# Reordering two VectorE operations in an attention and FFN kernel on eight cores: x1's sum and the shared product's add

### What is the reference?

```python
# x: [16, 2048, 1024] float32; 16 heads of 64, 2 key/value heads, a window of 256 keys
x = layernorm(x + attention(x) @ Wo + bo)       # "x1"
# FFN: complex product, the two halves of x1 are its real and imaginary parts
x_real, x_imag = split(x, 2)                    # 512 columns each
out_real = x_real @ W_real.T - x_imag @ W_imag.T + bias_real
out_imag = x_real @ W_imag.T + x_imag @ W_real.T + bias_imag
return layernorm(x + concatenate([out_real, out_imag]))
# attention(x): q, k, v = x @ W + b; softmax(q . k over the window) @ v
```

### What does the change do?

In stages 4 to 27 `x_sum` moves from the head of VectorE's stage to behind `x1_norm`. The add of the shared product, `f_residual3(r, True)`, moves from behind the second mask to ahead of it. No operation is added or removed, and no other engine's program changes.

```diff
             for s in range(NT):
                 p, o, r1, r = s - 1, s - 2, s - 3, s - 4
                 g, j = s // 4, s % 4
-                if 0 <= r < K3:
-                    x_sum(r)
                 if s == Q_END:
                     f_stats(r - 1, 0)
                     f_stats(r - 1, 1)
@@
                     else:
+                        x_sum(r)
                         if r >= 1:
                             f_stats(r - 1, 0)
                             f_stats(r - 1, 1)
                         f_residual3(r, False)
+                        f_residual3(r, True)
                         masked(s, 1)
-                        f_residual3(r, True)
                         o_residual(o, 0)
                         o_stats(o, 0)
                         v_out((g + 1) * 4 + j, 1)
```

### Where does the old version spend its time?

One profiled execution on the slowest core, in us unless ns is written; L12 is line 12 of the kernel. 1 busy time (PEld: TensorE's weight loads), 2 busy tenths in 40 slices (PEclk: granted clock), 3 DMA queues, 4 the chain that ended last, 5 costly groups with the idle time before them and its releaser, 6 DMA issues.

```text
span 505.9 us, 11362 instructions; the slowest of 8 cores (497.6 to 505.9 us)
## 1 busy us (share of the span) xinstructions
PE 464.8 (92%) x3832; PEld 218.4 (43%) x3832; DVE 390.4 (77%) x621; ACT 315.1 (62%) x396; POOL 169.2 (33%) x118
## 2 busy tenths in 40 slices
PE   0599998999999999999999999999999999899994
PEld 0454444444444444444444444444444444444542
DVE  0084568688887888788888888788887888999986
ACT  0125866566666677666676776666766766877633
POOL 8100223333233233332332333322332333333360
PEclk9999999999999999999999999999999999999998
DMA  6999954536654565556555665555544445476333
GB/s 64 164 171 169 257 130 106 105 85 145 146 121 107 130 145 117 123 138 147 121 128 109 144 125 119 139 142 123 120 106 116 124 126 86 115 167 177 86 84 125
DMA packets 82808, 65.15 MB, mean 129 GB/s; under 512 B 67776, under 2 KB 68288, under 8 KB 82752
## 3 DMA queue, kind: packets, MB, share of 16 engines
q1 hardware_dynamic: 75984, 51.17, 38.4%
q0 software_dynamic: 6768, 13.26, 20.2%
HBM read 44.63 MB, written 16.78 MB: 121 GB/s over the span
## 4 chain that ended last, share of the span: by engine, by line
PE 63%; DVE 18%; issue 10%; ACT 4%; DMA 3%; DVEq 1%; POOL 1%; ACTq 0%; POOLq 0%
PE pW L500 18%; PE pW L421 13%; PE pW L486 13%; PE pS L431 6%; DVE st L783 5%; PE pW L452 5%; DVE xr L778 4%; DVE attn L768 4%; DMA XT<-xt 3%; PE pW L411 3%; ACT EX L636 3%; PE pW L406 2%; DVE xb L778 2%; DVE Rrec L763 1%; DVE x L860 1%
## 5 line engine op out<-in xcount | busy, mean ns | idle before, releaser
L636 ACT ACTIVATE EX<-pS,shift 128x2048 bf16<-128x2048 f32 x96 | 188.6, 1965 | 63.5 <-PE pS L431 63.5
L369 POOL TENSOR_TENSOR xb<-x,beta_b 128x1024 f32<-128x1024 bf16 x32 | 68.3, 2135 | 205.6 <-DVE x L860 196.2
L421 PE MATMUL pW<-XT,wq_sb 128*128 128x512 bf16 x512 | 121.2, 382 | 0.0
L500 PE MATMUL pW<-wo_sb,attnT 128*128 128x512 bf16 x496 | 116.6, 379 | 1.2
L377 POOL TENSOR_TENSOR xr<-xr,bo_b 128x1024 f32<-128x1024 f32 x32 | 75.5, 2361 | 90.1 <-DVE EX L755 90.1
L623 ACT ACTIVATE QT<-pW,bq_sb 128x512 bf16<-128x512 f32 x64 | 44.0, 687 | 69.3 <-PE pW L421 67.4
L755 DVE TENSOR_TENSOR EX<-EX,mask_s 128x2048 bf16<-128x2048 bf16 x64 | 80.7, 1260 | 6.7 <-ACT EX L636 6.7
L830 DVE TENSOR_TENSOR xb<-pW,xb 128x1024 f32<-128x1024 f32 x48 | 58.6, 1222 | 21.4 <-PE pW L486 18.5
L500 PEld LDWEIGHTS pW<-wo_sb,attnT 128*128 128x128 bf16 x496 | 44.7, 97 | 63.3 <-issue 16.5
L421 PEld LDWEIGHTS pW<-XT,wq_sb 128*128 128x128 bf16 x512 | 46.4, 98 | 49.4 <-issue 3.4
L452 PEld LDWEIGHTS pW<-VB,EX 128*128 128x128 bf16 x1512 | 50.3, 97 | 34.2 <-issue 32.6
(11 more groups left out here) (77 smaller groups left out, 366.4 us busy)
## 6 DMA issues: line engine op xcount, KB each, us to landing
xr<-x SPq DMA_DIRECT2D x32, 512.0 KB, 4.0
y<-xb SPq DMA_DIRECT2D x31, 512.0 KB, 4.8
XT<-xt POOLq DMA_DIRECT2D x32, 256.0 KB, 5.3
wq_sb<-wq POOLq DMA_DIRECT2D x8, 256.0 KB, 22.1
wo_sb<-wo POOLq DMA_DIRECT2D x4, 512.0 KB, 37.0
bo_b<-bo SPq DMA_DIRECT2D x1, 512.0 KB, 8.4
beta_b<-beta SPq DMA_DIRECT2D x1, 512.0 KB, 5.5
y<-xb SPq DMA_DIRECT2D x2, 256.0 KB, 2.2
```

Source lines behind the costliest of these rows:

```text
L369: gp.tensor_tensor(xb[:, r1 % 4 * D:(r1 % 4 + 1) * D], x1[:, r1 % 2 * D:(r1 % 2 + 1) * D], beta_b, ALU.add).then_inc(gp_b, 1)
L421: i = pe.matmul(p, wq_sb[:, t * 1024 + c * 128:t * 1024 + (c + 1) * 128], rhs_x(g, c), start=c == 0, stop=c == 7)
L500: i = pe.matmul(ps, attnT[:, p % 2 * D + c * 128:p % 2 * D + (c + 1) * 128], wo_sb[:, half * 4096 + c * 512:half * 4096 + (c + 1) * 512], ...
L636: act.activation(EX[:, e0:e0 + 2048], pS, AF.Exp, bias=shift).then_inc(act_e, 1)
```

### How long did it take before?

| what | value |
|---|---|
| time, median of 3 runs | 504.89 us (504.47 to 505.76) |
| profiled execution, its own time | 507.39 us |
| its span (slowest core) | 505.9 us; all cores 497.6 to 505.9 us |
| granted TensorE clock, by core | 0.992 to 0.999 |
| PE busy | 464.8 us, 92% |
| DVE busy | 390.4 us, 77% |
| ACT busy | 315.1 us, 62% |
| POOL busy | 169.2 us, 33% |
| chain that ended last | PE 63%, DVE 18%, issue 10%, ACT 4%, DMA 3% |

### Faster or slower?

The kernel now needs 2.5% less time.

With both parts the kernel took 492.33 us (median, 491.39 to 494.21) beside 505.32 us (504.47 to 505.94) for the kernel before. The ratio is 0.9749, with a 95% interval of 0.9714 to 0.9783: 2.5% faster, by the ratio about 12.7 us. Some executions of this program run at a lower granted clock on one die and take 6% to 13% longer; every time and ratio here leaves them out.

The account below looks back on a forecast made before the run. TensorE was taken to set the pace in the 24 middle stages. Each was to shorten by about 0.26 us: 24 x 0.26 = 6.2 us, 504.9 - 6.2 = 498.7 us; predicted 498.9 us, range 497.2 to 502.3 us.

Parts of the forecast that it names:

- the mechanism of the first part: Middle stages: x1's sum, moved behind x1's normalisation, leaves VectorE's work that holds up the second attention-value product; 0.32 us.
- the race with TensorE: VectorE's work from last output projection to first-half normalisation, against TensorE's next score, first-half and Q products; lost by 0.28 us.
- the whole wait: Second attention-value product waiting for the first half's normalisation: 6.5 us in 23 cases, 0.28 us each.
- The swap adds no gain of its own: Shared product's add before second mask: no added work, bank freed 1.2 us earlier, avoiding a wait an earlier TensorE would meet.
- The mask has about 2.4 us to spare: Second mask would end near 254.4; its reader, the next first-half product, starts at 256.84.
- GpSimd's add a stage: GpSimd's residual add would start 1.2 us later, with a stage to spare.
- the sum fits into idle time: x1's sum falls into VectorE's idle time before the first FFN add, 1.17 us in one stage shown.
- The way to end slower: Sum and GpSimd's adds slow each other, delaying the FFN add: 0.1 us more lost per stage, 507.3 us; slower 0.05.

### Why was the prediction right in direction and too small by half?

The forecast was 498.9 us, 6 us faster, with a range of 497.2 to 502.3 us; the kernel took 492.33 us, about 12.7 us faster. The direction and the mechanism of the first part were right. The main cause of the measured outcome is that the change cut two waits of TensorE: the one at the second attention-value product by 0.33 us in each of the 24 middle stages, and the one at the second output projection by 0.23 us, all of it, in the 18 of them that have no K product. The prediction counted only the first.

- **The sum stands inside the race with TensorE and costs 0.32 us there.** Right. With the sum alone moved, the kernel took 497.75 us beside 505.92 us, and moved by just one step, to behind the first half's normalisation, it took 497.38 us. What counts is the stretch from the last output projection to that normalisation, not where later the sum goes.
- **Moving it covers the whole wait, 0.26 us a stage, 6.2 us in all.** Right mechanism, wrong size, and it does not cover the wait. The wait list gave 6.5 us in 23 cases, 0.28 us each, and that was cut to 0.26 us, without a reason. By start times the product came 2.14 us behind the Q product, and it comes 1.73 us behind it where nothing holds it, so the wait was 0.41 us; the list leaves out the 0.16 us that lie under the previous matmul's tail. The sum is the smaller of the two, so its cost sets the gain: the product now comes 1.81 us behind, 0.33 us earlier, and waits up to 0.08 us still. 24 x 0.33 = 7.9 us instead of 6.2 us.
- **The swap adds no gain of its own: without it an earlier TensorE would soon have met this wait.** Wrong, and this is the step that failed. The shared product's add ended at 254.34 and the projection into the same bank started at 254.49, which the forecast took for a near miss. It was a wait that had just ended. The projection came 0.68 us behind the V product, which needs 0.45 us. With the swap alone the step shrank to 0.45 us and the kernel took 502.40 us beside 505.92 us. With VectorE's order kept and the FFN products' banks changed, so that the shared product's result went into another bank, the projection was on time as well, and the 0.23 us stood ahead of the K product instead, which then took the late bank. In 18 stages that is 4.1 us, the term that the prediction put at nothing.
- **The mask has about 2.4 us to spare, GpSimd's add a stage, and the sum fits into idle time.** Right. After the change the mask ends 2.0 us ahead of its reader, TensorE's wait list names neither the mask nor GpSimd's add nor the sum, and VectorE's names no wait for GpSimd's residual add.
- **The way to end slower** (VectorE and GpSimd slowing each other) did not show: GpSimd's two adds average 2135 and 2363 ns after, 2135 and 2361 ns before.

Corrected, the sum is 7.92 + 4.14 = 12.1 us, beside 12.3 us between the same points of the two traces and about 12.7 us by the ratio. Of the 0.2 us between 12.1 and 12.3, most is in single stages: two of the kernel before are 0.35 us longer than their like, one of the kernel after is, and another of it is 0.20 us longer. The rest up to 12.7 us has no cause shown; it is within the interval, which is 3.5 us wide. (The prediction's own sum gives 498.7 us, and its forecast is 0.2 us above it without a reason.)

TensorE was 92% busy before and 94% after, in a kernel that became 2.5% faster, and the second wait lay almost wholly inside time that counted as busy, through matmul tails that overlap. The Trainium skill, "Perfetto Trace Analysis", section "Identifying the Most-Contended Engine", warns that matmul busy time is not a good measure of how close a kernel is to its roofline. The warning holds here. The reason that this page of the Trainium skill gives, that pipelined matmuls look smaller in the trace, is not the one seen here.

When the shared product's result went into another bank, the wait went to whatever product took the late bank next. The Trainium skill, "Perfetto Trace Analysis", section "Matmuls", says that independent matmul groups should rotate through different PSUM banks, so that the reading of one overlaps the next group's matmuls. This run agrees, and adds that it is worth asking which product takes the bank that is read last.

### What carries over to other kernels?

Where TensorE sets the pace, read its timeline by start-to-start distances and compare each pair of products with the same pair in a stage where nothing can be in the way: each wait shows short by the matmul's tail (0.16 us here), so that the one of 0.23 us was in no wait list and the one of 0.41 us was listed with 0.25 us. A pair that moved closer together is not thereby free: here 0.08 us of the first wait was left. If the last reader of a PSUM bank ends 0.15 us before the next product into that bank starts, take it for a wait, not for slack: both waits had 0.14 to 0.15 us there, and the products that waited for nothing 0.4 us and more. Then order VectorE's work by which of its results frees a bank or feeds a product first, and push what has slack (here a mask with 2 us, and a sum that in the kernel before was ready 6 us before its product) behind it.

### What did the runs show of the hardware that was not expected?

- A delay of 0.23 us on TensorE appeared as 0.07 us of nameless idle time, and one of 0.41 us as 0.25 us.
- The two waits, in one loop over the same two engines, were independent. Cutting either left the other at its full size (2.14 us and 0.68 us from start to start), and the savings added up to within 0.1 us over 24 stages.
- VectorE's aggregate, 0.21 us long, ends after the next operation has begun: the reciprocal behind it started 0.13 us after it. With an operation of 0.40 us between the two it was 0.44 us, so that operation cost 0.31 us there, and the stage 0.33 us, not 0.40 us.
